# Relative attention: from a looped schedule by heads to an unrolled schedule by pairs of heads

## The chip, the cores and the metric

The program runs on one core of a Trainium2 chip. It computes a stack of eight layers, one after the other, on 8 sequences of 256 tokens with 128 features. The metric is the device time of one execution in microseconds (us); of several executions the median is taken. Only the seventh layer, the attention with a relative position bias, is changed.

## The reference

The changed layer computes, for each of 8 sequences (b), 16 heads (h) of 64 channels (d), all in float32:

```
xn   = layernorm(x)
q, k, v = (xn @ Wq), (xn @ Wkv).split(2)      # each [b, 256, 16 heads, 64]
dots = einsum('bhid,bhjd->bhij', q, k) * 64 ** -0.5 + rel_bias(rel_emb)[h]
attn = softmax(dots)                           # 256 x 256 for each head
out  = einsum('bhij,bhjd->bhid', attn, v)
x    = x + (out.reshape(b, 256, 1024) @ Wo + bo)
```

## The kernel before

The layer is `relative_layer`. Five engines run their own instruction streams and meet at semaphores. TensorE (PE in the profile) does every product, ScalarE (ACT) the exponentials and some copies, VectorE (DVE) the maxima and the other copies, GpSimd (POOL) the scaling of the probabilities, SyncE (SP) the loads.

After a normalisation of the whole stream (`Norm`, 16 tiles of 128 tokens, turned on TensorE at L248), each engine runs `body(b, more)` for sequence b. The body is a hardware loop for seven sequences and is written out once more for the eighth (`sequences`). All products of a sequence share its body:

- `project` (L1666, L1667) gives q and k of a *block*, two heads of 64 channels on the 128 partitions. The 8 blocks of the next sequence are projected in the last four slots of a body, into banks 0, 1, 6 and 7. VectorE copies q and scales it (L1787), ScalarE copies k (L1753).
- The scores of a head (L1681) are two matmuls of 64 rows x 128 columns of the array, with 256 moving columns each. One head is done in a *slot*; there are 16 slots with scores and 4 more to drain. Both matmuls of a head read the same 64 partitions: 0 to 63 for an even head, 64 to 127 for an odd one. Head h writes bank h % 2.
- VectorE adds the bias and takes the row maximum (L1806, two instructions for a head, each followed by a read of the accumulator), ScalarE takes the exponential and its row sum (L1764, two, likewise), VectorE the reciprocal (L1815), GpSimd scales (L1647).
- TensorE turns the probabilities of a head with four transposes (L1709), three slots later. ScalarE (even heads, L1777) or VectorE (odd heads, L1822) copies them out of banks 2 and 3.
- In every second slot the weighted sums of one block, four matmuls of 128 rows x 64 columns (L1724), go to bank 4 or 5; the two heads of a block take turns and write partitions 0 to 63 and 64 to 127. VectorE copies the result (L1827).
- v of a sequence is projected in its first four slots (L1690) from a copy of the sequence made by GpSimd (L1641), and copied by ScalarE (L1770). The output product (L1733) is 16 matmuls at the end of the body, added by VectorE (L1830).

The order on each engine is written out by hand, and an engine that meets a wait holds everything behind it. In the trace a float32 matmul counts as two records.

## Time and profile before

| | |
|---|---|
| time, median of 3 runs | 1483.68 us (1483.19 to 1491.18) |
| the profiled execution's own time | 1484.28 us |
| its span, first to last instruction | 1482.1 us |
| busy share of the span, PE / DVE / ACT / POOL | 81% / 51% / 46% / 33% |
| the changed layer from its first projection to its last add | 946.30 to 1349.79 us |

The page names each instruction by its line, engine, operation and buffers (out<-in). In the rows of a timeline the first number is the start and the second the length of a run of like instructions, both in us; `x4` is how many records it joins, and a bracket at the end gives the idle time before it and what ended that. PE is a matmul, PEld a weight load. Matmuls overlap: a block's share of the engine is read from its start to the start of the next block, not from its length. The rows of windows give the stretch and its length, then for PE, PEld, DVE, ACT and POOL the busy time and in brackets the instructions, then the granted TensorE clock as a share of 2.4 GHz, the share of time in which the DMA engines moved data, and GB/s.

### The profile page before, as it was taken

The numbers are of one execution on the slowest core, as the hardware profiler recorded it, in microseconds if no ns is written. First come the engines' busy times: TensorE is split into PE (matmuls) and PEld (weight loads), VectorE is DVE, ScalarE is ACT, GpSimd is POOL, SyncE is SP. The second block draws the span as 40 slices with busy tenths as digits, with TensorE's granted clock in tenths as the row PEclk, the third lists the DMA queues.
The fourth block names the chain that finished last, engine by engine and source line by source line (L and its number), as shares of the span: only waits on it lengthen the run. The fifth ranks groups of instructions, "written<-read, shape, count | busy, mean of one in ns | idle before, by whom it ended". The sixth has DMA issues, their size and how long they took to land. (4 is left out here: it accounts for less than half of the span.)

```text
span 1482.1 us, 23208 instructions
## 1 busy us (share of the span) xinstructions
PE 1193.1 (81%) x6014; PEld 797.9 (54%) x6015; DVE 755.5 (51%) x2419; ACT 677.4 (46%) x1978; POOL 484.4 (33%) x629
## 2 busy tenths in 40 slices
PE   5549982899999995199835877599999999996884
PEld 2427761555555554167624655366666666664563
DVE  5672226546666644722267722564455545556622
ACT  4324431567777762044334433355446554652431
POOL 0017752102221110177500565133223322424473
PEclk9669995579999996599958799699999999997898
DMA  3401113000000004011121111200000000002113
GB/s 129 150 6 48 51 41 94 0 1 1 1 0 0 1 1 150 6 49 51 40 64 63 66 46 47 81 1 0 0 0 0 0 0 0 0 1 100 40 50 82
DMA packets 42354, 54.11 MB, mean 37 GB/s; under 512 B 7073, under 2 KB 36225, under 8 KB 41137
## 3 DMA queue, kind: packets, MB, share of 16 engines
q1 hardware_dynamic: 34096, 36.54, 7.4%
q0 software_dynamic: 8192, 16.79, 4.3%
q8 instruction: 30, 0.49, 0.1%
q14 instruction: 36, 0.29, 0.1%
HBM read 39.65 MB, written 13.66 MB: 36 GB/s over the span
## 5 line engine op out<-in xcount | busy, mean ns | idle before, releaser
L1647 POOL TENSOR_SCALAR rel_prob<-rel_prob,rel_rz 128x256 f32<-128x256 f32 x256 | 119.1, 478 | 273.1 <-DVE rel_rz L1815 272.5
L1764 ACT ACTIVATE rel_prob<-rel_prob,rel_nmax 128x256 f32<-128x256 f32 x256 | 128.0, 500 | 141.5 <-DVE rel_nmax L1806 141.5
L914 DVE TENSOR_TENSOR moe_hidden<-bank,moe_silu 128x352 f32<-128x352 f32 (+1 forms) x128 | 62.4, 487 | 251.6 <-ACT moe_silu L780 251.6
L715 PE MATMUL bank<-moe_wu,moe_xgT 128*128 x512 | 176.2, 468 | 0.9 <-DVE moe_hidden L914 0.8
L615 POOL DMA_INDIRECT moe_xg<-moe_tokens,moe_source x128 | 125.5, 980 | 149.1 <-DVE moe_source L897 111.3
L621 POOL DMA_INDIRECT moe_results<-moe_y,moe_target x128 | 125.7, 982 | 73.5 <-DVE moe_y L920 55.5
L1806 DVE CUSTOM_DVE_ANT_0 rel_prob<-bank,rel_bias 128x256 f32<-128x256 f32 x256 | 98.1, 421 | 98.4 <-PE bank L1681 98.4
L1681 PE MATMUL bank<-rel_kT,rel_qT 64*128 64x256 f32 x512 | 144.3, 402 | 0.6 <-ACT rel_kT L1753 0.6
L1296 PE MATMUL bank<-foc_prob,foc_v 128*32 128x256 f32 x512 | 138.0, 397 | 1.7 <-ACT foc_prob L1369 1.7
L248 PE MATMUL bank<-identity,stream_n 128*128 128x128 f32 x128 | 34.9, 433 | 126.7 <-DVE stream_n L207 73.0
L1450 DVE TENSOR_REDUCE foc_nmax<-bank 128x2 f32<-128x512 f32 x128 | 88.5, 691 | 92.7 <-PE bank L1265 88.2
L1376 ACT ACTIVATE foc_junk<-bank,foc_nmax 128x256 f32<-128x256 f32 x256 | 118.3, 470 | 34.4 <-DVE foc_nmax L1450 33.9
L1369 ACT ACTIVATE foc_prob<-bank,foc_gamma 128x512 f32<-128x512 f32 x128 | 87.9, 687 | 71.0 <-PE bank L1283 69.2
L780 ACT ACTIVATE moe_silu<-bank 128x352 f32<-128x352 f32 (+1 forms) x128 | 55.4, 433 | 131.6 <-PE bank L715 131.6
L1681 PEld LDWEIGHTS bank<-rel_kT,rel_qT 64*128 64x128 f32 x512 | 85.6, 186 | 52.2 <-issue 30.7
L715 PEld LDWEIGHTS bank<-moe_wu,moe_xgT 128*128 128x128 f32 x512 | 90.9, 198 | 36.4 <-issue 6.7
L1403 POOL TENSOR_TENSOR foc_zpow<-foc_z,foc_gamma 128x32 f32<-128x32 f32 x8 | 43.4, 5428 | 200.4 <-ACT foc_junk L1376 200.4
L733 PE MATMUL bank<-moe_wd,moe_hiddenT 128*128 (+1 forms) x672 | 96.7, 276 | 2.3 <-DVE moe_y L920 2.3
L248 PEld LDWEIGHTS bank<-identity,stream_n 128*128 128x128 f32 x128 | 23.6, 222 | 136.1 <-DVE stream_n L207 79.5
L733 PEld LDWEIGHTS bank<-moe_wd,moe_hiddenT 128*128 128x128 f32 (+1 forms) x672 | 85.0, 191 | 3.7 <-issue 3.7
L1709 PE MATMUL bank<-identity,rel_prob 128*128 128x128 f32 x512 | 82.4, 283 | 0.9 <-ACT rel_probT L1777 0.9
L774 ACT ACTIVATE moe_xgT<-bank 128x128 f32<-128x128 f32 x128 | 35.5, 277 | 100.5 <-PE bank L706 100.5
(304 smaller groups left out, 2266.5 us busy)
## 6 DMA issues: line engine op xcount, KB each, us to landing
moe_back<-moe_results SPq DMA_DIRECT2D x24, 256.0 KB, 4.2
moe_wu<-in_ffn_up SPq DMA_DIRECT2D x2, 2816.0 KB, 9.5
moe_wu<-in_ffn_up SPq DMA_DIRECT2D x2, 2048.0 KB, 8.4
rel_flip<-rel_table SPq DMA_DIRECT2D x1, 3072.0 KB, 10.5
moe_wd<-in_ffn_down SPq DMA_DIRECT2D x2, 1536.0 KB, 13.8
moe_tokens<-stream_n SPq DMA_DIRECT2D x8, 256.0 KB, 8.4
moe_xg<-moe_tokens,moe_source POOLq DMA_INDIRECT x128, 2.5
moe_results<-moe_y,moe_target POOLq DMA_INDIRECT x128, 2.3
```

Of the source, the lines that this page charges most:

```text
L615: pool.indirect_dma_start(xg[k % UNROLL][:, :], None, tokens.ap(), bass.IndirectOffsetOnAxis(ap=source[:, k:k + 1], axis=0)).then_inc(gath ...
L621: pool.indirect_dma_start(results.ap(), bass.IndirectOffsetOnAxis(ap=target[:, k:k + 1], axis=0), y[k % UNROLL][:, :], None).then_inc(scat ...
L715: ins = pe.matmul(c.bank[2 * half + t % 2][:, 0:F], xgT[t % 2][:, :], w, start=True, stop=True)
L733: ins = pe.matmul(y_bank[:, 0:D], hidT[t % 2][0:fn, n, :], w, start=(n == 0), stop=(n == NB - 1))
L1296: ins = pe.matmul(o_bank(blk)[r:r + ROWS, 0:N], v[n % 2][:, t, h, :], prob[h % 2][:, t, :], start=(t == 0), stop=(t == TPB - 1))
L1369: act.activation(prob[h % 2][:, :, :].rearrange("p t n -> p (t n)"), s2_bank(h)[:, :], ACT.Exp, scale=gamma[:, 0:1]).then_inc(prob_ready, 1)
L1376: ins = act.activation(junk[:, h % 2, t, :], s1_bank(h)[:, t * N:(t + 1) * N], ACT.Exp, bias=nmax[:, par, h, t:t + 1], accum_out=z1[:, par ...
L1450: dve.tensor_reduce(nmax[:, n % 2, h, :], s1_bank(h)[:, :].rearrange("p (t n) -> p t n", t=TPB), AX.X, ALU.max, negate=True).then_inc(max_ ...
L1647: ins = pool.tensor_scalar(prob[:, k, t, :], prob[:, k, t, :], rz[:, k, t:t + 1], 1.0, ALU.mult, ALU.mult)
L1681: ins = pe.matmul(s_bank(h)[:, t * N:(t + 1) * N], qT[r:r + HD, blk, t * P:(t + 1) * P], kT[r:r + HD, blk, :], start=True, stop=True)
L1764: ins = act.activation(prob[:, k, t, :], prob[:, k, t, :], ACT.Exp, bias=nmax[:, k, t:t + 1], scale=-1.0, accum_out=z[:, k, t:t + 1])
L1806: ins = dve.tensor_tensor_reduce(prob[:, k, t, :], s_bank(h)[:, t * N:(t + 1) * N], c.rel_bias[:, h, u:u + N], -1.0, 3e38, ALU.add, ALU.mi ...
```

## The change

The loop over sequences and the slot of one head are gone. The layer is now 64 *pairs* k (8 sequences x 8 blocks), written out in full as slots -2 to 64; slot s works on several pairs at once:

- scores of pair s+1, both heads together. The order is changed: for each half t of the queries first head 0 and then head 1, so that neighbouring matmuls read partitions 0 to 63 and 64 to 127 by turns, and they write two different banks (`s_bank(k, j)`, four banks in all).
- in every even slot the weighted sums of pairs s-2 and s-1, one behind the other, into the two halves of bank 6; VectorE copies both with one instruction of 512 columns.
- q and k of pair s+2 into the two halves of bank 7; ScalarE copies both with one instruction. The factor 64 ** -0.5 is now put into wq once, by GpSimd ahead of its first add (L1636 before), and TensorE waits for that.
- the transposes of pair s (8, banks 4 and 5), copied by ScalarE (head 0) and VectorE (head 1).
- then, in some slots, one 128x512 block of v of the next sequence (slots 4 to 7 of eight) or one half of the output product of the sequence before (slots 2 and 3 of eight). These too go to bank 7: `take_shared` makes each use of bank 7 wait until the one before has been copied out.

The copy of the sequence on GpSimd and the separate copies of q and k are gone; v and oT are held twice, q and k in a ring of four pairs, prob in a ring of three, probT of four.

```diff
-    BUF = 4
-    T_LAG, AV_LAG = 3, 4
-    SLOTS = HEADS + AV_LAG
...
+    PAIRS = B * NBLK
+    QRING, PRING, TRING = 4, 3, 4
...
+        s_bank = lambda k, j: c.bank[2 * (k % 2) + j]
+        pt_bank = lambda j: c.bank[4 + j]
+        o_half, shared = (lambda k: c.bank[6][:, (k % 2) * N:(k % 2 + 1) * N]), c.bank[7]
...
+            pool.tensor_scalar(wq[:, :, :], wq[:, :, :], SCALE, 1.0, ALU.mult, ALU.mult).then_inc(scaled, 1)
...
+            def project(k):
+                take_shared(("qk", k))
+                x = c.xnT[:, (k // NBLK) * N:(k // NBLK + 1) * N]
+                pe.matmul(shared[:, 0:N], wq[:, k % NBLK, :], x, start=True, stop=True)
+                pe.matmul(shared[:, N:2 * N], wk[:, k % NBLK, :], x, start=True, stop=True).then_inc(qk_proj, 1)
...
+            def scores(k):
+                pe.wait_ge(qk_ready, k + 1)
+                if k >= 2:
+                    pe.wait_ge(max_done, (k - 1) * HPB)
+                for t in range(TPB):
+                    for j in range(HPB):
+                        r = j * HD
+                        ins = pe.matmul(s_bank(k, j)[:, t * N:(t + 1) * N], qkT[r:r + HD, k % QRING, 0, t * P:(t + 1) * P],
+                                        qkT[r:r + HD, k % QRING, 1, :], start=True, stop=True)
...
+            for slot in SLOTS:
+                if 0 <= slot + 1 < PAIRS:
+                    scores(slot + 1)
+                if 0 <= slot - 2 and slot % 2 == 0:
+                    weigh(slot - 2)
+                    weigh(slot - 1)
+                for kind, n in jobs_of(slot):
+                    if kind == "qk":
+                        project(n)
+                if 0 <= slot < PAIRS:
+                    turn(slot)
+                for kind, n in jobs_of(slot):
+                    if kind == "v":
+                        project_v(n)
+                    if kind == "y":
+                        output(n)
...
+                if 0 <= slot + 1 < PAIRS:
+                    exponentials(slot + 1, 0)
+                if slot + 2 < PAIRS:
+                    act.wait_ge(qk_proj, slot + 3)
+                    act.activation(qkT[:, (slot + 2) % QRING, :, :], halves(shared), ACT.Copy).then_inc(qk_ready, 1)
+                if 0 <= slot + 1 < PAIRS:
+                    exponentials(slot + 1, 1)
+                if 0 <= slot < PAIRS:
+                    act.wait_ge(pt_done, slot * HPB + 1)
+                    act.activation(probT[:, slot % TRING, 0, :, :], halves(pt_bank(0)), ACT.Copy).then_inc(pt_read_act, 1)
```

On TensorE, before, in the middle of a body (rel_kT,rel_qT are scores, identity,rel_prob transposes, rel_probT,rel_v weighted sums, and the REGISTER_ALU rows carry no work), two heads read:

```order
L1681 MATMUL bank<-rel_kT,rel_qT 128x256 x2
L1709 MATMUL bank<-identity,rel_prob 128x128 x4
L1679 REGISTER_ALU
L1681 MATMUL bank<-rel_kT,rel_qT 128x256 x2
L1706 REGISTER_ALU
L1709 MATMUL bank<-identity,rel_prob 128x128 x4
L1724 MATMUL bank<-rel_probT,rel_v 64x256 x4
```

On TensorE of the changed kernel an even slot and the odd slot behind it, with a block of v in each, read (rel_qkT are scores, stream_nT,rel_wq and rel_wk the projections):

```order
L1695 MATMUL bank<-rel_qkT 128x256 x4
L1711 MATMUL bank<-rel_probT,rel_v 64x256 x8
L1669 MATMUL bank<-stream_nT,rel_wq 128x256
L1670 MATMUL bank<-stream_nT,rel_wk 128x256
L1722 MATMUL bank<-identity,rel_prob 128x128 x8
L1675 MATMUL bank<-rel_wv,stream_nT 128x512
L1695 MATMUL bank<-rel_qkT 128x256 x4
L1669 MATMUL bank<-stream_nT,rel_wq 128x256
L1670 MATMUL bank<-stream_nT,rel_wk 128x256
L1722 MATMUL bank<-identity,rel_prob 128x128 x8
L1675 MATMUL bank<-rel_wv,stream_nT 128x512
```

The scores of two heads have moved together, the transposes of two heads too, the weighted sums of four heads stand in one place, and the projections, once at the end of a body, stand between scores and transposes in every slot.

On ScalarE of the changed kernel one slot with a copy of v reads (L1752 are the exponentials, two for each head):

```order
L1761 ACTIVATE rel_v<-bank 128x512
L1752 ACTIVATE rel_prob,rel_z<-rel_prob,rel_nmax 128x256 x2
L1766 ACTIVATE rel_qkT<-bank 128x512
L1752 ACTIVATE rel_prob,rel_z<-rel_prob,rel_nmax 128x256 x2
L1771 ACTIVATE rel_probT<-bank 128x512
```

The copy of q and k has moved behind the exponentials of head 0 of the pair; before, the copies of k stood behind the last exponentials of a sequence, two in each of the last four slots.

## Rows read from the trace of the kernel before

**Rows 1.** Page, the granted TensorE clock in 40 slices of the span

```profile
PEclk9669995579999996599958799699999999997898
```

**Rows 2.** Windows: whole layer, one sequence of the loop, the written-out last sequence

```profile
946.30:1349.82 403.52, 395.98 (x2112) 258.58 (x2112) 207.47 (x840) 211.85 (x673) 121.89 (x264) 0.99 0.00 0
1105.38:1155.17 49.79, 49.19 (x265) 32.13 (x264) 25.91 (x105) 26.32 (x84) 15.23 (x33) 1.00 0.00 0
1304.54:1349.82 45.28, 42.52 (x233) 26.29 (x232) 23.18 (x98) 23.36 (x76) 14.88 (x32) 1.00 0.01 1
```

**Rows 3.** Timeline of PE, transposes, scores and weighted sums in mid-sequence

```profile
1115.33 0.66 PE L1709 MATMUL bank<-identity,rel_prob 128*128 128x128 f32 x4
1115.91 1.13 PE L1681 MATMUL bank<-rel_kT,rel_qT 64*128 64x256 f32 x4
1116.97 0.66 PE L1709 MATMUL bank<-identity,rel_prob 128*128 128x128 f32 x4
1117.56 1.08 PE L1724 MATMUL bank<-rel_probT,rel_v 128*64 128x256 f32 x8
1118.57 1.13 PE L1681 MATMUL bank<-rel_kT,rel_qT 64*128 64x256 f32 x4
```

**Rows 4.** Timeline of PE, projections with transposes between them

```profile
1140.09 0.70 PE L1666 MATMUL bank<-stream_nT,rel_wq 128*128 x2
...
1141.06 0.59 PE L1666 MATMUL bank<-stream_nT,rel_wq 128*128 x2
...
1141.92 0.60 PE L1709 MATMUL bank<-identity,rel_prob 128*128 128x128 f32 x4
1142.36 0.60 PE L1666 MATMUL bank<-stream_nT,rel_wq 128*128 x2
```

**Rows 5.** Timeline of PE, one block of v; the output product and what follows

```profile
1106.44 1.12 PE L1690 MATMUL bank<-rel_wv,rel_xb 128*128 128x512 f32 x2
...
1151.41 3.83 PE L1733 MATMUL bank<-rel_wo,rel_oT 128*128 128x128 f32 x32 [0.60 <-DVE rel_oT L1827]
1155.17 1.13 PE L1681 MATMUL bank<-rel_kT,rel_qT 64*128 64x256 f32 x4
```

**Rows 6.** Timeline of all engines, from a head's scores to a copy on ACT

```profile
1109.61 1.13 PE L1681 MATMUL bank<-rel_kT,rel_qT 64*128 64x256 f32 x4
...
1110.92 0.43 DVE L1806 CUSTOM_DVE_ANT_0 rel_prob<-bank,rel_bias 128x256 f32<-128x256 f32 x1 [1.02 <-PE bank L1681]
...
1111.73 0.51 ACT L1764 ACTIVATE rel_prob<-rel_prob,rel_nmax 128x256 f32<-128x256 f32 x1 [0.53 <-DVE rel_nmax L1806]
...
1112.73 0.57 ACT L1770 ACTIVATE rel_v<-bank 128x512 f32<-128x512 f32 x1
```

**Rows 7.** Timeline of DVE, the last copy ahead of the output product

```profile
1150.85 0.42 DVE L1827 COPY rel_oT<-bank 128x256 f32<-128x256 f32 x1 [1.03 <-PE bank L1724]
```

**Rows 8.** Timeline of all engines, the start of the layer

```profile
939.72 2.54 POOL L1636 TENSOR_TENSOR stream<-stream,rel_bo 128x512 f32<-128x512 f32 x2 [16.83 <-DMA rel_bo<-in_rel_bo]
...
946.30 1.19 PE L1666 MATMUL bank<-stream_nT,rel_wq 128*128 128x256 f32 x2 [0.73 <-issue]
...
948.38 0.38 ACT L1753 ACTIVATE rel_kT<-bank 128x256 f32<-128x256 f32 x1 [0.88 <-PE bank L1667]
```

**Rows 9.** Groups of GpSimd instructions by line in the layer

```profile
L1647 POOL TENSOR_SCALAR rel_prob<-rel_prob,rel_rz 128x256 f32<-128x256 f32 x256 | 119.1, 478 | 273.1 <-DVE rel_rz L1815 272.5
```

**Rows 10.** Timeline, the end of the layer

```profile
1342.36 0.66 PE L1709 MATMUL bank<-identity,rel_prob 128*128 128x128 f32 x4
...
1349.37 0.42 DVE L1830 TENSOR_TENSOR stream<-stream,bank 128x256 f32<-128x256 f32 x1 [3.93 <-PE bank L1733]
```

**Rows 11.** Timeline of PE, last scores of a looped and of the written-out sequence

```profile
1137.43 1.13 PE L1681 MATMUL bank<-rel_kT,rel_qT 64*128 64x256 f32 x4
...
1336.60 1.13 PE L1681 MATMUL bank<-rel_kT,rel_qT 64*128 64x256 f32 x4
```

**Rows 12.** Windows in other layers, TensorE not fully busy

```profile
240.00:300.00 60.00, 42.44 (x126) 27.79 (x127) 34.80 (x80) 25.07 (x85) 14.05 (x10) 0.50 0.03 8
...
1380.00:1400.00 20.00, 16.91 (x105) 11.81 (x103) 17.07 (x46) 10.18 (x17) 9.50 (x8) 1.00 0.04 13
```

More of the change, by code:

```diff
@@ L1621, in _ @@
+        SLOTS = range(-2, PAIRS + 1)
+        order = [job for slot in SLOTS for job in jobs_of(slot)]
+        before = dict(zip(order[1:], order))
         @block.sync
@@ L1737, in _, with take_shared @@
[L1737 to L1744 removed]
+            pe.wait_ge(scaled, 1)
+            def take_shared(job):
+                kind, n = before.get(job, (None, 0))
+                if kind == "qk":
+                    pe.wait_ge(qk_ready, n + 1)
+                if kind == "v":
+                    pe.wait_ge(v_ready, n + 1)
+                if kind == "y":
+                    pe.wait_ge(y_added, n + 1)
@@ new lines, in output @@
+            def output(n):
+                take_shared(("y", n))
+                b, t = n // TPB, n % TPB
+                for i in range(NBLK):
+                    if i in (0, NBLK - 2):
+                        pe.wait_ge(o_read, (b * NBLK + (NBLK - 2 if i == 0 else NBLK)) // 2)
+                    ins = pe.matmul(shared[:, 0:D], oT[:, (b % 2) * NBLK + i, t * P:(t + 1) * P], wo[:, i, :],
+                                    start=(i == 0), stop=(i == NBLK - 1))
+                ins.then_inc(y_done, 1)
@@ L1833, in _, with maximum @@
-            sequences(dve, body)
+            def maximum(k, j):
+                dve.wait_ge(s_done, k * HPB + j + 1)
+                if k >= PRING:
+                    dve.wait_ge(pt_done, (k - PRING) * HPB + j + 1)
+                for t in range(TPB):
+                    u = P - P * t
+                    ins = dve.tensor_tensor_reduce(prob[:, k % PRING, j, t, :], s_bank(k, j)[:, t * N:(t + 1) * N],
+                                                   c.rel_bias[:, k % NBLK * HPB + j, u:u + N], -1.0, 3e38,
+                                                   ALU.add, ALU.min, nmax[:, k % PRING, j, t:t + 1])
+                ins.then_inc(max_done, 1)
@@ new lines, in inverse @@
+            def inverse(k, j):
+                dve.wait_ge(exp_done, k * HPB + j + 1)
+                dve.reciprocal(rz[:, k % PRING, j, :], z[:, k % PRING, j, :]).then_inc(rz_done, 1)
+            for slot in SLOTS:
+                for kind, n in jobs_of(slot - 1):
+                    if kind == "y":
+                        if n == 0:
+                            dve.wait_ge(xbo_done, CHUNKS)
+                        dve.wait_ge(y_done, n + 1)
+                        dve.tensor_tensor(c.x[:, n, :], c.x[:, n, :], shared[:, 0:D], ALU.add).then_inc(y_added, 1)
+                if 0 <= slot + 1 < PAIRS:
+                    maximum(slot + 1, 0)
+                    maximum(slot + 1, 1)
+                if 0 <= slot - 2 and slot % 2 == 0:
+                    at = (slot - 2) % (2 * NBLK)
+                    dve.wait_ge(av_done, slot)
+                    dve.tensor_copy(oT[:, at:at + 2, :], halves(c.bank[6])).then_inc(o_read, 1)
+                if 0 <= slot + 1 < PAIRS:
+                    inverse(slot + 1, 0)
+                if 0 <= slot < PAIRS:
+                    dve.wait_ge(pt_done, slot * HPB + 2)
+                    dve.tensor_copy(probT[:, slot % TRING, 1, :, :], halves(pt_bank(1))).then_inc(pt_read_dve, 1)
+                if 0 <= slot + 1 < PAIRS:
+                    inverse(slot + 1, 1)
@@ L1838, in lay_out @@
+            for n in range((B - 1) * TPB, B * TPB):
+                dve.wait_ge(y_done, n + 1)
+                dve.tensor_tensor(c.x[:, n, :], c.x[:, n, :], shared[:, 0:D], ALU.add).then_inc(y_added, 1)
+            dve.wait_ge(y_added, B * TPB)
 def lay_out(i):
```

256 lines of the change are left out of this document (74 added, 182 removed).

## The prediction

> **What bounds the kernel now.** I read four views, from the coarse to the fine. The windows come first: from the first projection of the changed layer to its last add 403.5 us pass, and TensorE is busy in 396.0 of them; one looped sequence takes 49.79 us, with TensorE busy for 49.19, ScalarE for 26.3, VectorE for 25.9 and GpSimd for 15.2 [rows 2]. So TensorE is the bound, at the full granted clock (2.4 GHz) [rows 1, 2], and what the others do matters only through waits. Next the timeline of TensorE gives the price of each block, from start to start: scores of one head 1.06 us, four transposes 0.58 or 0.59, weighted sums of a pair 1.01 [rows 3]; a projection of q and k 0.97 behind another kind of block and 0.86 behind its own kind, and four transposes only 0.44 between projections [rows 4]. A change of kind between scores, weighted sums and the full array thus costs something: 0.11 to enter a projection, and 0.14 for the two ends of the transposes. Four records of 256 columns take 0.86 without it, so scores pay 1.06 - 0.86 = 0.20 for both ends and weighted sums 0.15.
>
> What the reader should see in [rows 3]: the weighted sums are eight records of 256 columns in 1.01 us, the scores four in 1.06. The two halves of the array's columns work at the same time; the scores, which use one half of its rows, go one after the other.
>
> The straight-line copy of a body is no slower than the looped one. From the first to the last scores it is 1336.60 - 1304.54 = 32.06 us, and 1137.43 - 1105.38 = 32.05 in the loop [rows 2, 11]. Unrolling by itself I put at nothing; its bounds from this pair are 0.0 to 0.1 us for a sequence.
>
> **The change, part by part.**
>
> *Scores.* Neighbouring matmuls now use the other half of the rows and another bank. No row shows row halves together. The bounds: nothing gained, 8 records at 0.86 / 4 = 0.215, or 1.72 + 0.20 = 1.92 for a pair; or as the column halves do, 0.86 + 0.20 = 1.06. I take 1.06, since the nearest row, the weighted sums [rows 3], has the same length, type and alternation of heads, and the banks differ.
>
> *Fewer changes of kind.* Before, a pair of heads went scores, transposes, scores, transposes, weighted sums: five changes. Now an odd slot is scores 1.06 + projection 0.97 + eight transposes 2 x 0.44 + 0.09 to leave them (0.20 less 0.11) = 3.00. An even slot has 1.01 + 0.86 = 1.87 more for the two weighted sums of which the second changes no kind: 4.87. Four of each are 31.5 us. Four blocks of v, 1024 columns each like a projection (their 1.12 us length [rows 5] holds their exit too), are 4 x 0.86 = 3.4. The output product was 3.76 for 32 records [rows 5] and stays 3.8. TensorE's work for a sequence falls from 49.2 to **38.7**.
>
> *The new wait.* Bank 7 holds q and k of pair s+2, then v or the output, then q and k again. ScalarE's one copy of q and k stands behind the exponentials of head 0 of pair s+1, which wait for the maximum, which waits for the scores that open the slot. Behind the waiting matmul on TensorE stands everything of the next slot. The chain, from the start of the scores: 1.31 to VectorE's start, 0.81 to ScalarE's, 1.00 for the exponentials, 0.57 for a copy of 512 columns [rows 6], 0.14 from a copy's end (1151.27) to TensorE [rows 5, 7]: 3.83. In an even slot TensorE is busy for 4.8 until then, and nothing is lost. In an odd slot it reaches the next user of bank 7 after 2.91, and loses 0.92; without v or output the next scores wait for the same copy, and lose 0.83. Four odd slots: 3.6 us for a sequence. For waits passing two semaphores I add 0.1 a slot, an estimate, 0.8: **43.1** for a sequence, 5.39 a slot. The bounds of this estimate are 0 and 0.3 a slot (the second is the rival below).
>
> *The other engines.* ScalarE gives 8 copies of k at 0.38 [rows 8] for 8 of 0.57 [rows 6]: 26.3 + 1.5 = 27.8 of 43.1 us. VectorE loses eight scalings of q; GpSimd keeps two scalings of 0.48 a head [rows 9]. None is near 43. One copy for two pairs of weighted sums saves VectorE some tenths in each even slot, hidden behind TensorE; it would cost 8 x 0.2 if that cover went.
>
> *The start.* GpSimd scales 1024 columns of wq ahead of its adds: four times 0.48 = 1.9 us [rows 9], from 939.72 on [rows 8]. Part of it delays VectorE's normalisation, part only GpSimd: 0 to 1.9, I take 1.5, because the normalised tiles are what the first projection waits for. Then the pipeline must fill, and here each step waits for the last: first projection and copy 2.9 us (at half the clock: 946.30 to 948.38 for q and k [rows 8], plus a copy), scores 0 to the copy of q and k of pair 1 and first v 4.4, its copy and second v 2.7, scores 1 to the copy of pair 2 3.9, then v, its copy behind exponentials and transposes, and v again 3.2: 17.1, and 1.2 more if the clock stays low for some more of it: **18.3** until slot 1.
>
> *The rest.* 63 slots x 5.39 = 339.6, less the v that the last sequence has no successor for (3.4) and the output the first has no predecessor for (3.8): **332.4**. The drain: before, 1349.79 - 1342.36 = 7.4 from the last transposes to the last add [rows 10]. Now the output goes in two halves that share bank 7, with an add between them (0.4 and a wait of 0.1 to 0.2 on each side); and there are four more transposes: **9.2**.
>
> Sum: 1.5 + 18.3 + 332.4 + 9.2 = 361.4 against 403.5, a gain of 42.1. On the profiled execution's own 1484.3 us that is 1442; the median of the runs lies 0.6 lower, so **1441**.
>
> **A rule against the change.** With TensorE shorter, the copies out of PSUM stand on the path, as the odd slots show above; their share is 27.8 of 43.1 us. The Trainium skill, TensorEngine Tiling, section PSUM Bottleneck, says that packing the array speeds TensorE but not the emptying of PSUM, which may become the bound; by that rule the gain would be smaller and the first rival below the likely case. The rows give ScalarE a third of its time free, so I keep the sum.
>
> **The rivals.**
>
> *ScalarE's chain fills every slot.* If work of neighbouring slots does not overlap as sketched (exponentials of the next pair behind transposes' copy of this one), a slot is 1.31 + 0.81 + 1.00 + 0.57 + 1.00 + 0.57 = 5.26, + 0.29 for half a copy of v, + 0.14 = 5.7. That is 0.3 more for 64 slots, 20 us: 1461. For it: all of this is in order on one engine. Against it: the scores of the next pair need only banks read long before.
>
> *The clock stays at 1.2 GHz for a while.* The fill leaves TensorE gaps, and now each odd slot too. In an earlier layer it was busy for 42.4 of 60 us at a granted 0.50; in a later one for 16.9 of 20 at 1.00 [rows 12], and 39 of 43 is nearer to the second. If the first sequence ran at half clock, it would take 77 and not 43: + 34, 1475. The Trainium skill, TensorE: Matmul & The Clock Gate, section What's actually happening, has the low level as the default, which activity releases; the two windows agree with it.
>
> *Row halves do not overlap.* The one that ends slower. The scores of a pair then cost 0.86 more, in odd slots too, since the chain starts behind them: 64 x 0.86 = 55 us: 1441 + 55 = 1496. The gain is gone once less than about a quarter of the overlap comes (42 of 55 us lost). For it: no row shows it. Against it: the column halves. The Trainium skill, TensorE: Matmul & The Clock Gate, section The mechanism, has matmuls in different row groups run together; by it the forecast holds.
>
> **How the numbers follow.** My forecast 0.76, with 1429 to 1452 as its own range (0 to 0.25 us a slot for the second semaphore, 0 to 1.9 at the start). ScalarE's chain 0.08 (1452 to 1465), low clock 0.04 (1455 to 1480), no or little overlap 0.10 (1480 to 1505), others 0.02. Leaving out the slowest 0.12 and a little at each end gives the range 1428 to 1463. A measurement of this kernel tells about 0.5% from no change. Faster by more than that (below 1476) is everything but the non-overlap and a part of the low clock: 0.88; within it 0.03; slower 0.09.
>
> **What the profile after would show.** Scores of a pair as eight records in 1.06 us, starting two by two; 1.9 us instead would be the last rival. A sequence of eight slots in 43 us, odd slots of about 3.9 without v, even ones of about 4.9. TensorE idle in odd slots only, its releaser ScalarE's copy of q and k; idle in even slots too would be the first rival. Granted clock 1.00 from at most 15 us behind the first projection on. The layer 361 us long, the fill about 18 of it, GpSimd's scaling of wq about 1.9 us. I should be wrong above all if the row halves take turns, or if a wait that I have at 0.14 us is several tenths in every slot.

## The result and the profile after

| | kernel before | changed kernel |
|---|---|---|
| median of the runs | 1483.95 us (1483.19 to 1491.18) | 1423.93 us (1422.89 to 1425.83) |
| profiled execution, own time | 1484.28 us | 1423.47 us |
| first projection to last addition of the layer | 403.5 us | 343.1 us |
| one sequence in the middle | 49.79 us | 41.76 us |

The ratio is 0.9587 (95% interval 0.9555 to 0.9618). The kernel is 60 us faster, where 42 were forecast, and the measured time lies 4 us below the lower end of the forecast range. All of it comes from the changed layer: 403.5 - 343.1 = 60.4, and the profiled executions differ by 60.8. The program also has a slower state, and the ratios, here and in the experiments, leave out executions in it, so a ratio need not be the quotient of two medians.

The granted TensorE clock over the span, the row that answers to [rows 1]:

```profile
PEclk9668995559999999559986879959999999996898
```

Windows of the whole layer and of one sequence of the changed kernel, to be held against [rows 2]. The columns are the stretch, its length, then busy time and count of PE, PEld, DVE, ACT and POOL, the granted clock, and DMA.

```profile
946.72:1289.83 343.11, 321.16 (x2112) 221.81 (x2112) 179.76 (x752) 215.08 (x673) 119.16 (x256) 0.99 0.00 1
1101.06:1142.82 41.76, 39.62 (x266) 27.57 (x265) 22.47 (x94) 26.68 (x84) 14.89 (x33) 1.00 0.00 1
```

The number of matmul records in the layer is the same as before, 2112, but TensorE is busy for 321 us and not for 396. The reader is to see that busy time vanished although no matmul was removed: matmuls now lie side by side, and fewer changes of kind stand between them. TensorE is still the bound, but it is no longer busy all the time: 2.1 us of a sequence are idle in the windows, against 0.6 before.

The timeline of TensorE shows both (start, length, line, operation, count, and the idle time before with its releaser). It begins with an odd slot, and the even slot begins at 1111.53:

```profile
1106.87 1.13 PE L1695 MATMUL bank<-rel_qkT 64*128 64x256 f32 x8
1107.93 0.70 PE L1669 MATMUL bank<-stream_nT,rel_wq 128*128 128x256 f32 x2
1108.47 0.59 PE L1670 MATMUL bank<-stream_nT,rel_wk 128*128 128x256 f32 x2
1108.90 1.04 PE L1722 MATMUL bank<-identity,rel_prob 128*128 128x128 f32 x8
1110.47 1.12 PE L1675 MATMUL bank<-rel_wv,stream_nT 128*128 128x512 f32 x2 [0.54 <-ACT rel_qkT L1766]
1111.53 1.13 PE L1695 MATMUL bank<-rel_qkT 64*128 64x256 f32 x8
1112.60 1.95 PE L1711 MATMUL bank<-rel_probT,rel_v 128*64 128x256 f32 x16
1114.47 0.70 PE L1669 MATMUL bank<-stream_nT,rel_wq 128*128 128x256 f32 x2
1115.01 0.59 PE L1670 MATMUL bank<-stream_nT,rel_wk 128*128 128x256 f32 x2
1115.44 1.04 PE L1722 MATMUL bank<-identity,rel_prob 128*128 128x128 f32 x8
1116.31 1.10 PE L1675 MATMUL bank<-rel_wv,stream_nT 128*128 128x512 f32 x2
```

Eight records of scores, two heads, take 1107.93 - 1106.87 = 1.06 us; before, four took the same [rows 3]. Two pairs' weighted sums take 1.87. The odd slot (4.66 us) has the wait for ScalarE's copy of q and k, the even slot none. The eight transposes end their turn at about 1109.77 (1108.90 and 0.87, as in the even slot from 1115.44 to 1116.31), so TensorE loses 0.70 us until 1110.47. The row has only 0.54 of idle time, because it counts from the end of the last transpose's record and not from the end of the turn.

What it waits for, from the timeline of all engines in the same odd slot; these rows answer to [rows 6]:

```profile
1108.04 0.42 DVE L1784 CUSTOM_DVE_ANT_0 rel_prob<-bank,rel_bias 128x256 f32<-128x256 f32 x1 [1.10 <-PE bank L1695]
...
1108.85 0.51 ACT L1752 ACTIVATE rel_prob<-rel_prob,rel_nmax 128x256 f32<-128x256 f32 x1 [1.14 <-DVE rel_nmax L1784]
...
1109.85 0.57 ACT L1766 ACTIVATE rel_qkT<-bank 128x512 f32<-128x512 f32 x1
```

Scores to VectorE 1.17, VectorE to ScalarE 0.81, exponentials 1.00, copy 0.57, copy's end (1110.42) to TensorE 0.05: 3.60 us, where the prediction had 3.83.

The start and the end of the layer, from the timeline of all engines, to be held against [rows 8] and [rows 10]:

```profile
939.44 1.21 POOL L1636 TENSOR_SCALAR rel_wq<-rel_wq 128x1024 f32<-128x1024 f32 x1 [16.78 <-DMA rel_bo<-in_rel_bo]
...
946.72 1.19 PE L1669 MATMUL bank<-stream_nT,rel_wq 128*128 128x256 f32 x2 [0.73 <-issue]
...
1281.46 0.66 PE L1722 MATMUL bank<-identity,rel_prob 128*128 128x128 f32 x4 [0.87 <-POOL rel_prob L1646]
...
1282.47 0.66 PE L1722 MATMUL bank<-identity,rel_prob 128*128 128x128 f32 x4 [0.36 <-POOL rel_prob L1646]
...
1283.06 2.03 PE L1711 MATMUL bank<-rel_probT,rel_v 128*64 128x256 f32 x16
...
1287.45 2.05 PE L1684 MATMUL bank<-rel_wo,rel_oT 128*128 128x128 f32 x16 [0.38 <-DVE stream L1816]
...
1289.54 0.29 DVE L1816 TENSOR_TENSOR stream<-stream,bank 128x128 f32<-128x128 f32 x1 [2.14 <-PE bank L1684]
```

GpSimd's scaling of wq takes 1.21 us. The first projection comes 0.42 us later than before (946.72 against 946.30), in an execution that had reached the layer 0.3 us earlier (GpSimd starts at 939.44, before at 939.72), so its own delay is about 0.7 us. VectorE's normalisation, which the projection waits for, took 8.06 us in place of 7.32. From the last four transposes to the last addition 7.36 us pass, against 7.43 before. The second half of the output waits for the addition of the first (the bracket of the row at 1287.45).

### The profile page after: what moved, and what is told of

It reads as the page before. It is cut to its first block and busy times, and to the rows that moved or that the text cites. A ratio compares the mean times of both kernels' runs of the same rounds, so it can differ in the third digit from the quotient of the medians.

```text
span 1421.7 us, 21959 instructions
## 1 busy us (share of the span) xinstructions
PE 1119.6 (79%) x6014; PEld 761.8 (54%) x6015; DVE 727.6 (51%) x2331; ACT 680.7 (48%) x1978; POOL 483.0 (34%) x622
## 5 line engine op out<-in xcount | busy, mean ns | idle before, releaser
L1752 ACT ACTIVATE rel_prob<-rel_prob,rel_nmax 128x256 f32<-128x256 f32 x256 | 127.2, 499 | 85.3 <-DVE rel_nmax L1784 85.3
L1784 DVE CUSTOM_DVE_ANT_0 rel_prob<-bank,rel_bias 128x256 f32<-128x256 f32 x256 | 93.3, 421 | 56.2 <-PE bank L1695 55.8
L1695 PE MATMUL bank<-rel_qkT 64*128 64x256 f32 x512 | 73.5, 406 | 6.1 <-ACT rel_qkT L1766 6.1
L706 PE MATMUL bank<-identity,moe_xg 128*128 128x128 f32 x128 | 42.3, 330 | 43.4 <-DMA moe_xg<-moe_tokens,moe_source 22.4
L1296 PEld LDWEIGHTS bank<-foc_prob,foc_v 128*32 128x32 f32 x512 | 46.8, 111 | 49.5 <-issue 6.4
```

Source lines behind the costliest of these rows:

```text
L1296: ins = pe.matmul(o_bank(blk)[r:r + ROWS, 0:N], v[n % 2][:, t, h, :], prob[h % 2][:, t, :], start=(t == 0), stop=(t == TPB - 1))
L1695: ins = pe.matmul(s_bank(k, j)[:, t * N:(t + 1) * N], qkT[r:r + HD, k % QRING, 0, t * P:(t + 1) * P], qkT[r:r + HD, k % QRING, 1, :], star ...
L1752: ins = act.activation(part, part, ACT.Exp, bias=nmax[:, k % PRING, j, t:t + 1], scale=-1.0, accum_out=z[:, k % PRING, j, t:t + 1])
L1784: ins = dve.tensor_tensor_reduce(prob[:, k % PRING, j, t, :], s_bank(k, j)[:, t * N:(t + 1) * N], c.rel_bias[:, k % NBLK * HPB + j, u:u + ...
```

## Experiments

Every kernel was timed against the kernel before on its own chip. What the rest of the program takes around the layer changes from one execution to the next, and the granted clock there with it: 1075 to 1097 us in the profiled executions (their own time less the layer). The kernel before alone ran from 1480.48 to 1497.71 us on one chip. So an edit's effect is read first from the layer of its own trace (first projection to last addition) and from a sequence in its middle, which repeat within 0.2 us, and then from the ratio.

| kernel | layer, us | sequence, us | median, us | ratio to before (95%) |
|---|---|---|---|---|
| before | 403.5 | 49.79 | 1483.95 | 1 |
| changed | 343.1 | 41.76 | 1423.93 | 0.9587 (0.9555 to 0.9618) |
| changed again, other chip | 343.2 | 41.76 | 1424.53 | 0.9576 (0.9535 to 0.9617) |
| before, unrolled | 403.0 | 49.7 | 1490.18 | 0.9985 (0.9944 to 1.0026) |
| before, unrolled, two semaphores fewer | 402.8 | 49.7 | 1477.73, one run | |
| scores head by head | 343.3 | 41.78 | 1432.56 | 0.9617 (0.9571 to 0.9664) |
| scores apart | 410.9 | 48.30 | 1487.28 | 0.9983 (0.9944 to 1.0022) |
| scores apart, again | 410.8 | 48.30 | 1485.66 | 0.9980 (0.9937 to 1.0023) |
| scores apart, sums each slot | 404.4 | 48.72 | 1488.84 | 0.9982 (0.9945 to 1.0018) |
| sums each slot | 327.2 | 39.60 | 1414.65 | 0.9463 (0.9393 to 0.9533) |
| sums each slot, again | 327.2 | 39.60 | 1414.40 | 0.9481 (0.9430 to 0.9532) |
| copy of q and k first in odd slots | 328.5 | 39.44 | 1416.72 | 0.9501 (0.9437 to 0.9566) |
| the same, sums behind the projection | 338.7 | 40.96 | 1423.33 | 0.9530 (0.9489 to 0.9571) |
| sums split | 353.5 | 42.98 | 1446.73, one run | |

**1. Unrolling alone.** The loop of the kernel before is written out, nothing else:

```diff
-            with engine.Fori(0, B - 1) as b:
-                body(b, True)
-            body(B - 1, False)
+            for b in range(B):
+                body(b, b < B - 1)
```

> The kernel before with its hardware loop over seven sequences written out, nothing else. The looped and the written-out copy of a body ran within 0.1 us of each other in the trace before, so 1484 within 1 us. Rival, unrolling is a part of the gain (loop ends, register arithmetic): up to 1 us for a sequence, 1476 to 1480.

Measured: ratio 0.9985, the interval holds 1, and this window of the layer:

```profile
956.68:1359.70 403.02, 396.05 (x2112) 258.65 (x2112) 207.15 (x840) 211.97 (x673) 122.16 (x264) 0.99 0.00 1
```

Unrolling takes 0.5 us off the layer. That step of the prediction holds.

**2. The two heads one after the other in the queue.** The order of the two loops around the scores' matmuls is changed:

```diff
-                for t in range(TPB):
-                    for j in range(HPB):
+                for j in range(HPB):
+                    for t in range(TPB):
```

> The changed kernel with one thing undone: the scores of a pair are issued head by head again (two matmuls on rows 0 to 63, then two on rows 64 to 127). Wait theory: each pair's scores take 1.92 us instead of 1.06, but odd slots already waited 0.70 us for ScalarE's copy of q and k, and head 0's maximum starts no later than now, so an odd slot loses only 0.86 - 0.70 = 0.16 and an even one 0.86: 32 x 1.02 = 33 us, 1457. Rival, the sum of my prediction (the chain starts behind all scores of the pair, so nothing is absorbed): 64 x 0.86 = 55 us, 1479. If the row halves never were the gain: no change, 1424.

Measured: no change in the layer (343.3 us, 41.78 a sequence). The timeline of TensorE in this kernel still has the eight records in 1.07 us:

```profile
1106.91 1.14 PE L1695 MATMUL bank<-rel_qkT 64*128 64x256 f32 x8
1107.98 0.70 PE L1669 MATMUL bank<-stream_nT,rel_wq 128*128 128x256 f32 x2
```

Its single records start at 1106.910, 1106.924, 1107.231, 1107.245 and so on, two by two, 14 ns apart instead of 7. The two records that count up the heads' semaphore, each the last of its head, are the last two, at 1107.663 and 1107.676. VectorE agrees: it is idle until the first head's scores are done, and it starts 1.17 us behind their start, as in the changed kernel. So the second head's first record starts 14 ns behind the first head's first, though three more of the first head stand ahead of it in the queue. The edit did not separate the heads, so both prices that I had put on it fall, and it says nothing about what the overlap is worth.

**3. The two heads truly apart.** A matmul that uses all rows, the projection, is put between the heads' scores:

```diff
                 if 0 <= slot + 1 < PAIRS:
-                    scores(slot + 1)
+                    scores(slot + 1, 0)
+                for kind, n in jobs_of(slot):
+                    if kind == "qk":
+                        project(n)
+                if 0 <= slot + 1 < PAIRS:
+                    scores(slot + 1, 1)
...
-                for kind, n in jobs_of(slot):
-                    if kind == "qk":
-                        project(n)
```

(The projection is ahead of the weighted sums here.)

> The changed kernel with one edit: the projection of the slot stands between the scores of the pair's first head and those of its second, so that the two row halves cannot run side by side. Overlap theory: every slot's scores take 1.72 us of TensorE and not 0.86; 64 times 0.86 is 55 us, of which the 0.70 us of waiting in 32 odd slots hide 22: layer 343 plus 33 = 376 us, a sequence 45.9 us, time 33 us over the changed kernel, ratio to the kernel before 0.981. Rival (the halves side by side are worth little, as running them head by head in one stretch cost nothing): layer within 5 us of 343, time within 5 us of the changed kernel.

Measured: the whole gain is gone, ratio 0.9983. The timeline of TensorE, and windows of a sequence, of the layer and of its start:

```profile
1050.27 1.13 PE L1695 MATMUL bank<-rel_qkT 64*128 64x256 f32 x4
1051.33 0.70 PE L1669 MATMUL bank<-stream_nT,rel_wq 128*128 128x256 f32 x2
1051.87 0.59 PE L1670 MATMUL bank<-stream_nT,rel_wk 128*128 128x256 f32 x2
1052.39 1.13 PE L1695 MATMUL bank<-rel_qkT 64*128 64x256 f32 x4
1053.45 1.95 PE L1711 MATMUL bank<-rel_probT,rel_v 128*64 128x256 f32 x16
```

```profile
1170.96:1219.26 48.30, 48.27 (x266) 31.95 (x265) 22.84 (x94) 27.79 (x86) 14.93 (x33) 1.00 0.00 1
952.70:1363.63 410.93, 406.69 (x2112) 265.16 (x2112) 182.50 (x752) 224.12 (x673) 119.34 (x256) 0.95 0.00 1
952.70:996.00 43.30, 41.24 (x92) 22.05 (x92) 8.14 (x40) 16.27 (x44) 5.59 (x12) 0.50 0.00 1
```

Each head's four records take 1.06 us again, the wait of the odd slots is gone, and TensorE is busy for 48.27 of 48.30 us. Without anything side by side, each slot pays 1.06 us more for scores, so the mechanism of the overlap theory holds and its rival falls. Its number does not: the loss is 68 us in the layer and not 33, for two reasons that I had left out. One is in every slot: scores, projection, scores makes two changes of kind more, and 16 of them at 0.14 us (experiment 6) are 2.2 us for a sequence; 41.76 - 2.8 of wait + 6.9 of overlap + 2.2 = 48.1, measured 48.30. The 0.14 us are an estimate here, as experiment 6 prices other changes than these. The other is at the start: the granted clock stays at 0.50 for at least 43 us, though TensorE is busy for 41 of them; in the changed kernel it rises 7 us behind the first projection. To see whether that was chance, the kernel was run once more:

> The kernel with the projection between the two heads' scores, unedited, once more: in the first profile of it the granted clock stayed at 0.50 for the first 43 us of the layer (953 to 996 us), against 7 us in the changed kernel, and the layer was 410.9 us for 48.3 us a sequence. If the late rise is chance from one execution to another, it rises here within 25 us of the first projection and the layer is near 8 x 48.3 + 5 = 391 us (the fill and drain of the changed kernel, 343.1 less 8 x 41.76 = 9 us, give 395 at most). If the edit causes it, it comes again: 0.50 for over 35 us and a layer over 405 us.

The same two windows of that run (the layer, its stretch at 0.50):

```profile
948.15:1358.92 410.77, 406.54 (x2112) 264.96 (x2112) 182.37 (x752) 224.04 (x673) 119.11 (x256) 0.95 0.00 1
948.15:992.00 43.85, 41.79 (x94) 22.48 (x95) 8.47 (x41) 16.27 (x44) 5.58 (x12) 0.50 0.00 1
```

It came again, so in this kernel the late rise goes with the edit. What the start and end of the layer cost: the layer beyond eight sequences is 410.8 - 8 x 48.30 = 24.4 us, and 343.1 - 8 x 41.76 = 9.0 in the changed kernel, so 15.4 us more, of which no run says how much is the clock alone.

The tie with the kernel before is therefore a sum of two things. A sequence of 48.30 us is still 1.5 us shorter than the 49.79 before, 12 us in all; the ends of the layer, 24.4 us where the kernel before has 403.5 - 8 x 49.79 = 5.2, take 19 back. So the layer is 7 us longer than before, which the ratio does not show.

**4. Apart, and the sums of each pair in a slot of its own.** Both edits, this one and the next:

> The scores apart as in the run beside it, and the weighted sums of each pair in a slot of its own, as in the earlier run. Overlap theory: no wait is left that could hide anything, so the whole 55 us show: a sequence 39.6 plus 6.9 = 46.5 us, layer 326.6 plus 55 = 382 us, time 39 us over the changed kernel, ratio to the kernel before 0.985; so with scores apart the paired sums are the better (6 us), with scores side by side the worse (16 us). Rival (the paired sums cost 16 us whatever the scores do): layer 360, below the run beside it.

Windows of a sequence and of the layer:

```profile
1156.11:1204.83 48.72, 48.72 (x265) 31.62 (x265) 23.08 (x99) 27.55 (x84) 14.89 (x32) 1.00 0.00 1
946.10:1350.48 404.38, 400.57 (x2112) 257.34 (x2112) 184.79 (x784) 221.92 (x673) 119.13 (x256) 0.97 0.00 1
```

Nothing waits, so all of the overlap shows: 39.60 + 6.9 + 2.2 = 48.7, measured 48.72. With the scores apart the paired sums save 0.4 us for a sequence, where experiment 5 has them cost 2.2. The rival, which has them cost the same in both, falls by the sequences. The expected sizes, 46.5 us a sequence and a layer of 382, missed, as they left out the changes of kind and the clock. The layer is even 6.4 us shorter than with the paired sums (404.4 against 410.8), although its sequences are longer: 14.6 us lie outside eight sequences and not 24.4, and the clock rose sooner (about 24 us behind the first projection against over 43). The ratios, 0.9982 and 0.9983, cannot tell the two kernels apart.

**5. The pairing of the sums, and the wait.** Two ways to take the wait of the odd slots away. In the first each slot has the sums of one pair, which TensorE does while ScalarE gets to its copy (VectorE's copy of the sums is then one of 256 columns in each slot, and the last output stands one slot later):

```diff
-                if 0 <= slot - 2 and slot % 2 == 0:
+                if 0 <= slot - 2 < PAIRS:
                     weigh(slot - 2)
-                    weigh(slot - 1)
```

> The changed kernel with the weighted sums of one pair in every slot and one copy of 256 columns for each, in place of two pairs in every second slot. Wait theory: TensorE's blocks for two slots grow by one change of kind, 0.15 us, but the work moved into the odd slot covers its wait of 0.70 us for ScalarE's copy: about 0.5 us less for two slots, 16 to 19 us in all, 1405 to 1408. Rival, fewer changes of kind and fewer copies are what pays: 32 x 0.15 = 5 us slower or more, 1429 to 1435.

In the second the sums stay paired, and ScalarE in odd slots takes the copy of q and k ahead of head 0's exponentials:

```diff
-                if 0 <= slot + 1 < PAIRS:
+                if slot % 2 == 0 and 0 <= slot + 1 < PAIRS:
                     exponentials(slot + 1, 0)
...
+                if slot % 2 and 0 <= slot + 1 < PAIRS:
+                    exponentials(slot + 1, 0)
```

(The last two lines stand behind the copy.)

> The changed kernel with one instruction of ScalarE moved: in odd slots the copy of q and k goes ahead of the exponentials of head 0 instead of behind them. No work is added or left out. Wait theory: q and k of pair s+2 are projected when head 0's maximum is ready or just before, so the copy ends 1.0 us earlier, the odd slots' wait of 0.70 us on bank 7 goes, and what is left is a little waiting of the weighted sums on ScalarE's last copy: 32 x 0.5 to 0.6 = 16 to 19 us faster, 1405 to 1408. Rival, ScalarE's work as a whole sets the pace of odd slots: its order then moves nothing, 1424, or the exponentials pushed back by 0.57 us make it slower by up to 18 us.

A sequence of the first kernel, in a window and, for a slot without another job, in TensorE's timeline:

```profile
1129.62:1169.22 39.60, 39.60 (x265) 27.19 (x264) 23.19 (x99) 27.17 (x85) 14.93 (x32) 1.00 0.00 1
```

```profile
1133.63 1.13 PE L1695 MATMUL bank<-rel_qkT 64*128 64x256 f32 x8
1134.69 1.08 PE L1711 MATMUL bank<-rel_probT,rel_v 128*64 128x256 f32 x8
1135.71 0.70 PE L1669 MATMUL bank<-stream_nT,rel_wq 128*128 128x256 f32 x2
1136.24 0.59 PE L1670 MATMUL bank<-stream_nT,rel_wk 128*128 128x256 f32 x2
1136.68 1.04 PE L1722 MATMUL bank<-identity,rel_prob 128*128 128x128 f32 x8
1137.64 1.14 PE L1695 MATMUL bank<-rel_qkT 64*128 64x256 f32 x8
```

TensorE is busy for all of the 39.60 us. The same of the second kernel, and the wait that is left in it (`issue` means that the view names no releaser):

```profile
1124.04:1163.48 39.44, 39.22 (x266) 27.57 (x265) 22.41 (x96) 26.70 (x85) 14.95 (x32) 1.00 0.00 1
```

```profile
1132.98 1.08 PE L1711 MATMUL bank<-rel_probT,rel_v 128*64 128x256 f32 x8
1134.29 1.08 PE L1711 MATMUL bank<-rel_probT,rel_v 128*64 128x256 f32 x8 [0.22 <-issue]
```

In the second kernel odd slots fall from 4.66 to 3.94 us with a block of v, from 5.59 to 4.87 with the output, from 3.60 to 3.00 without either: 0.72, 0.72, 0.72 and 0.60, together 2.8 us for a sequence. That is the price of the wait. Of it 2.2 and 2.3 us are won: the first kernel pays four changes of kind more, the second 0.45 us in the even slot below. Two edits on two engines thus agree on the cause. The layer is 16 and 15 us shorter. The time fell by less than the 16 to 19 us expected, about 10 and 8 by the medians (against 1424.53, on another chip), 17 and 11 by the ratios; the rest of the program took 1097 and 1089 us in these two profiled executions, against 1080 in the changed kernel's. The first was run once more:

> The weighted sums of each pair in a slot of its own once more, with more rounds: no wait is left, a sequence 39.60 us, layer 326.9 us from first projection to last addition, 16 us under the changed kernel's 343.1. Wait theory: ratio to the kernel before 0.948, under the changed kernel's 0.958 with intervals that do not meet. Rival (the layer's 16 us come back elsewhere in the program): ratio 0.955 to 0.960.

Layer 327.2 again, ratio 0.9481, and the rival, by which the 16 us come back elsewhere in the program (0.955 to 0.960), falls; the interval (0.9430 to 0.9532) ends just below where the changed kernel's two begin (0.9535 and 0.9555). This version beats both kernels, by about 1% against the changed one.

In the second kernel the even slot behind the 3.00 us slot grew from 6.74 to 7.18, by the wait of the second pair's sums shown above. I put it down to ScalarE's copy of the transposes, which comes late behind a slot so short. The view names no releaser, but in the timeline of all engines that copy (L1773) ends at 1134.19, 0.10 us ahead of the sums. I tried to cover the wait with the projection:

```diff
-                if 0 <= slot - 2 and slot % 2 == 0:
-                    weigh(slot - 2)
-                    weigh(slot - 1)
                 for kind, n in jobs_of(slot):
                     if kind == "qk":
                         project(n)
+                if 0 <= slot - 2 and slot % 2 == 0:
+                    weigh(slot - 2)
+                    weigh(slot - 1)
```

> ScalarE's order in odd slots as in the run with the qkT copy first, and in even slots the weighted sums behind the projection. Wait theory: in that earlier run the wait of odd slots was gone (4.66 became 3.94 us), but the even slot with an output block grew from 6.74 to 7.18, because the second pair's sums wait there for the probT copy of a short odd slot; 0.86 us of projection ahead of the sums covers that, so a sequence takes 39.43 less 0.45 = 39.0 us, the layer 343.1 less 22 = 321 us, and the time is 22 us under that of the changed kernel. Rival (the 0.45 us are TensorE's own work, or another wait): 39.4 us or more for a sequence, layer 324 to 328, time 15 to 18 us under the changed kernel.

It did what it was to do there (6.81), but a sequence takes 40.96 us. From its window and its timeline:

```profile
1129.05:1170.01 40.96, 39.50 (x266) 27.20 (x265) 22.04 (x96) 26.95 (x85) 14.90 (x32) 1.00 0.00 1
```

```profile
1118.43 1.14 PE L1695 MATMUL bank<-rel_qkT 64*128 64x256 f32 x8
1120.29 0.70 PE L1669 MATMUL bank<-stream_nT,rel_wq 128*128 128x256 f32 x2 [0.73 <-ACT rel_v L1761]
```

The projection writes bank 7, which ScalarE has still to empty of the last slot's v. In the changed kernel the two pairs of sums hid that copy. Even slots behind a slot with v grew by 0.87 and 0.95 us (5.82 to 6.69, 4.88 to 5.83). My expectation missed this wait.

**6. The price of a change of kind.** The second pair's sums are put behind the transposes:

```diff
                     weigh(slot - 2)
-                    weigh(slot - 1)
...
                 if 0 <= slot < PAIRS:
                     turn(slot)
+                if 0 <= slot - 2 and slot % 2 == 0:
+                    weigh(slot - 1)
```

> The changed kernel with the second pair's weighted sums of an even slot behind the transposes instead of beside the first pair's. Change-of-kind theory: an even slot without another job has one change more, one with a job two; at 0.16 us each (from the 39.60 us against 39.43 plus the 0.45 that one slot waits there, 0.62 for four) that is 1 + 3 x 2 = 7 changes or 1.1 us for a sequence, 42.9 us, and the layer 352 us. Rival (changes of kind cost nothing by themselves): 41.8 us for a sequence.

A window of a sequence and an even slot's end in the timeline:

```profile
1137.94:1180.92 42.98, 40.79 (x265) 27.12 (x264) 21.67 (x95) 26.92 (x85) 14.89 (x32) 1.00 0.00 1
```

```profile
1130.25 1.04 PE L1722 MATMUL bank<-identity,rel_prob 128*128 128x128 f32 x8
1131.21 1.08 PE L1711 MATMUL bank<-rel_probT,rel_v 128*64 128x256 f32 x8
1132.23 1.12 PE L1675 MATMUL bank<-rel_wv,stream_nT 128*128 128x512 f32 x2
```

Even slots without another job grew from 4.88 to 5.03 us, with v from 5.82 to 6.08, with the output from 6.74 to 7.01: 0.15 for one change, 0.13 each for two. The slot without a job behind them grew by 0.27, by a wait on GpSimd. The sum is 1.2 us, as measured (42.98 - 41.76), of which 0.9 are changes of kind, where 1.1 were expected. The Trainium skill, TensorEngine Tiling, section Key Properties, has a change of the tiling mode drain TensorE; the 0.13 to 0.15 us agree with it.

**7. The 1.31 us to VectorE.** The unrolled kernel before, without the two semaphores by which GpSimd and VectorE count their heads:

```diff
-                    pool.sem_inc(held_pool, 1)
-                        dve.sem_inc(held_dve, 1)
```

> The kernel before, unrolled, without its two semaphores that GpSimd and VectorE count up for looped waits. Semaphore theory: VectorE's start behind the scores was late by one such increment on its own queue, so 1.31 us from the start of a head's scores to VectorE becomes 1.17 as in the changed kernel; TensorE is the bound, so the layer stays at 403 us. Rival (the 0.14 us are the four records' own length, and the changed kernel has 1.17 only because two heads run side by side): 1.31 stays.

The timeline of all engines, from a head's scores to VectorE in a slot with a block of v, as in [rows 6]: first in the unrolled kernel of experiment 1, which has the two semaphores, then in this one:

```profile
1119.74 1.13 PE L1680 MATMUL bank<-rel_kT,rel_qT 64*128 64x256 f32 x4
...
1121.05 0.42 DVE L1805 CUSTOM_DVE_ANT_0 rel_prob<-bank,rel_bias 128x256 f32<-128x256 f32 x1 [1.02 <-PE bank L1680]
```

```profile
1106.11 1.13 PE L1679 MATMUL bank<-rel_kT,rel_qT 64*128 64x256 f32 x4
...
1107.27 0.42 DVE L1803 CUSTOM_DVE_ANT_0 rel_prob<-bank,rel_bias 128x256 f32<-128x256 f32 x1 [1.02 <-PE bank L1679]
```

With the semaphores it is 1121.05 - 1119.74 = 1.31 us, as in [rows 6], so unrolling changes nothing here; without them it is 1107.27 - 1106.11 = 1.16. The 0.15 were the extra semaphore, not the scores. The layer stays at 402.8 us, as expected.

**8. The changed kernel once more**, as a neighbour to experiments 3, 4 and the last of 5:

> The changed kernel once more, unedited, so that its neighbours in this group have it on the same chip. Both theories: layer 343.1 us from the first projection to the last addition, 41.76 us for a sequence, ratio to the kernel before 0.959.

It repeats: layer 343.2, sequence 41.76, ratio 0.9576.

## Why the prediction was right in direction and wrong in size

**Right: TensorE bound, unrolling free, row halves together.** The term of 1.06 us for a pair's scores was exact. It was taken from the weighted sums' rows by likeness, with no row of row halves behind it, and it had the largest risk in the prediction; the rival that has the halves take turns fell. Experiments 3 and 4 show how much hangs on it: of the 8.0 us that a sequence gained, 6.5 go when the scores are pulled apart, and with the late clock the new order ties with the old one. Part of that is not the overlap itself. Scores that lie together also save changes of kind, and here they go with an early rise of the clock. All these scores write two different banks by turns; whether the overlap needs that, no run shows.

**Right: the place of the new wait.** Odd slots only, at the next user of bank 7, released by ScalarE's copy of q and k. The rule of the Trainium skill, TensorEngine Tiling, section PSUM Bottleneck, which the prediction weighed, shows in this much: 2.8 of 41.8 us for a sequence wait for a copy out of PSUM, but for its place in ScalarE's queue and not for ScalarE's load (26.7 of 41.8 us). Moving the copy, experiment 5, takes the wait away without making any engine faster. The first rival, ScalarE's chain filling every slot, fell: even slots don't wait.

**Wrong: the terms of the sum around it.** The forecast sum was 361.4 us, measured 0.4 + 343.1 = 343.5, so 17.9 us too much. By the prediction's terms:

| term | forecast | measured | difference |
|---|---|---|---|
| delay of the first projection | 1.5 | 0.4 | 1.1 |
| first projection to slot 1 (963.69) | 18.3 | 17.0 | 1.3 |
| 63 slots | 332.4 | 319.4 | 13.0 |
| drain (1283.06 to 1289.83) | 9.2 | 6.8 | 2.4 |

The failed step is the one on the 63 slots, 13.0 of the 17.9 us. The mechanism in it was right, its sizes were not. For a sequence the forecast had 43.1, the trace 41.76:

- The 0.1 us a slot that I added for waits passing two semaphores, 0.8 for a sequence, does not exist. It was a pad without a row behind it, and its lower bound, zero, was right. Eight times, it is 6.4 us.
- The wait of an odd slot was 0.9 and is 0.70, so 0.8 for a sequence and again 6.4 in all. Both parts of the chain that were too long came from rows of before that held something else. The 1.31 us to VectorE held a semaphore that the change removes (1.17 in the changed kernel, 1.16 in experiment 7). The 0.14 us from a copy's end to TensorE, read at the output product, are 0.05 here.
- TensorE's work was forecast 38.7 and is 41.76 - 2.8 = 39.0, 2 us in all the other way.
- The last two slots project nothing, which I forgot to take off: they took 6.5 us (1276.56 to 1283.06), where two slots without another job take 4.88 + 3.60 = 8.5. Other ends make up the small rest.

The start was too dear because I priced 1024 columns on GpSimd as four times 256 columns (4 x 0.48 = 1.9 us); one instruction took 1.21, and the first projection came about 0.7 later, of which 0.3 do not show in the 0.4 of the table, as the changed kernel's execution came to the layer that much earlier. The fill was too dear by the 1.2 us that I had added for a clock that stays low longer; its other terms, 17.1, met the 17.0 measured. The drain was counted from pair 63's transposes, which the 63 slots hold already. From the start of those (1281.46) it is 8.4 us, so 1.6 of the 2.4 were counted twice. The other 0.8 are waits that I took over: before, the last weighted sums and the output each waited for a copy by VectorE, and now pair 62's sums and the first half of the output stand in that time.

All these misses but the work's point the same way. The bounds stated for the range, no pad and no delay at the start, give 1441 - 6.4 - 1.5 = 1433 us, so the lower ends of 1429 and 1428 had 4 to 5 us of room that no term explains, and the time is below even those. The odd wait, the fill and the drain stood at their full size, as if their prices were known; these three and the forgotten projections are what put the time below it.

**What a better forecast would have looked for.** The pairing of the sums, which names the change, is a loss here: 16 us of the layer. The rows of before give it: an odd slot is 1.87 us shorter than an even one, and the chain through ScalarE fits into neither evenly. I priced the wait, and did not compare with the sums spread over both slots, where a slot of 4.01 us covers the chain of 3.60.

**Open.** Why the clock rises late with the scores apart. The granted clock goes to 1.00 about 4 us behind the first projection in all three profiled executions with the old order of work (experiments 1 and 7 are two of them), during the sixteen projections in a row that open the layer. It is about 7 us in all eight with the heads' scores side by side, in the changed kernel 2 us behind the end of the first such scores; in the two with ScalarE's copy moved it falls back once to 0.50 before it stays up. With the scores apart it is 24, 44 and 45 us. That is a regularity of these kernels and not a cause, and no run takes the start of the layer apart. That is also why the 15 us at the ends of the layer in experiment 3 can't be split further.

## What to carry to other kernels

Here two matmuls on the two halves of the array's rows, writing two banks, ran at once when nothing that uses all rows stood between them, and the order within such a stretch did not matter; what mattered is what was put in between. When work is batched into every second slot, look at the short slot: a chain that fits into the mean slot may not fit into it, and then spreading the work evenly, or moving one copy ahead in another engine's queue, can give more than the batching, as it did here. And a number read between two engines in the old kernel may hold an increment that the new one does not have; a pad that no row supports belongs at the end of the range, not in the sum.

## What the runs showed of the hardware that was not expected

- **The order in the queue was not kept in time within a stretch of half-array matmuls.** With the heads one after the other in the queue, the second head's first record started 14 ns behind the first head's first and 307 ns ahead of the first head's second, as read from the two records that count up the semaphore. The Trainium skill, TensorE: Matmul & The Clock Gate, section The mechanism, has matmuls start and end strictly in their order; the trace of experiment 2 disagrees for starts, and the measurement decides.
- **The granted clock stayed at 0.50 for at least 43 us while TensorE was busy for 41 of them** (42 of 44 in the second execution), in a kernel that differs from the changed one in TensorE's order alone.
- **One more semaphore increment ahead of VectorE's instruction took about 0.15 us** (experiment 7: 1.31 against 1.16 us from the scores to VectorE).
- **One GpSimd instruction over 1024 columns took 1.21 us**, four over 256 columns 1.91.
